# Two attention prologues run in four interleaved quarters instead of whole tensors, on one Trainium2 core

**Profile.** How to read it: one execution, slowest core, us unless ns; L and a number is a source line. 1 busy time by engine, 2 the same in 40 slices (tenths; PEclk the granted TensorE clock), 3 DMA queues, 4 the chain that set the end, 5 groups by cost and what they waited for, 6 DMA issues and landing times.

```text
span 1907.5 us, 28374 instructions
## 1 busy us (share of the span) xinstructions
PE 1517.4 (80%) x8084; PEld 655.2 (34%) x8084; DVE 1276.5 (67%) x2879; ACT 886.0 (46%) x1706; POOL 433.3 (23%) x291
## 2 busy tenths in 40 slices
PE   6666565449999999998408803999999999859999
PEld 2222222222333333332406702233333333246665
DVE  8599997548888888881521124888888888234444
ACT  3743331012777777777102202277777777712111
POOL 5389797020101001111150061010000111100000
PEclk9889899765999999999558956599999999959999
...
DMA packets 60626, 91.78 MB, mean 48 GB/s; under 512 B 13017, under 2 KB 41121, under 8 KB 60545
## 3 DMA queue, kind: packets, MB, share of 16 engines
...
q0 software_dynamic: 2048, 4.20, 1.0%
...
## 4 chain that ended last, share of the span: by engine, by line
PE 67%; DVE 20%; POOL 4%; ACT 4%; issue 3%; DMA 2%; SPq 1%; DVEq 0%; POOLq 0%; ACTq 0%
PE psum_a L978 17%; PE psum_a L960 14%; PE psum_b L948 12%; DVE arena L616 5%; DVE arena L590 4%; PE psum_a L1616 3%; PE psum_b L1616 3%; PE psum_b L353 2%; PE psum_b L1625 2%; ACT psum_a L514 2%; DVE extra L1149 2%; PE psum_a L1625 2%; POOL expert_inputs L1366 2%; POOL arena L1372 2%; PE psum_a L963 2%
## 5 line engine op out<-in xcount | busy, mean ns | idle before, releaser
L1088 ACT ACTIVATE arena<-psum_a 128x512 f32<-128x512 f32 (+3 forms) x1280 | 595.2, 537 | 199.7 <-PE psum_a L960 106.6
L1149 DVE TENSOR_REDUCE extra<-psum_b 128x1 f32<-128x512 f32 x768 | 487.1, 684 | 75.4 <-PE psum_b L948 73.7
L948 PE MATMUL psum_b<-arena 72*128 72x512 bf16 (+3 forms) x1280 | 424.6, 370 | 53.8 <-DMA arena<-k_parts 52.2
L960 PE MATMUL psum_a<-arena 75*128 75x512 bf16 (+3 forms) x1280 | 417.3, 354 | 3.7 <-ACT arena L1088 3.7
L978 PE MATMUL psum_a<-arena,extra 128*32 128x512 f32 x2560 | 344.4, 610 | 1.8 <-ACT arena L1088 1.4
L1146 DVE CUSTOM_DVE_ANT_0 extra<-psum_b,mask_q 128x512 bf16<-128x512 f32 (+3 forms) x512 | 224.6, 487 | 80.2 <-PE psum_b L948 67.4
L960 PEld LDWEIGHTS psum_a<-arena 75*128 75x128 bf16 x1280 | 118.7, 98 | 353.1 <-ACT arena L1088 285.5
L329 POOL TENSOR_TENSOR arena<-arena,extra 128x1024 f32<-128x1024 f32 x48 | 170.8, 3571 | 41.8 <-DVE arena L616 29.6
L948 PEld LDWEIGHTS psum_b<-arena 72*128 72x128 bf16 x1280 | 119.2, 100 | 173.7 <-DMA arena<-k_parts 52.5
L894 POOL TENSOR_TENSOR arena<-arena 128x512 f32<-128x512 f32 x64 | 81.7, 1277 | 414.9 <-ACT arena L1079 281.0
L1079 ACT ACTIVATE arena<-psum_a 128x512 f32<-128x512 f32 x128 | 76.5, 597 | 94.0 <-PE psum_a L978 94.0
...
## 6 DMA issues: line engine op xcount, KB each, us to landing
...
extra<-c_rows SPq DMA_DIRECT2D x32, 512.0 KB, 3.5
...
k_parts<-arena SPq DMA_DIRECT2D x10, 512.0 KB, 5.7
q_parts<-arena SPq DMA_DIRECT2D x6, 512.0 KB, 5.1
arena<-in_L_ffn_w_dram SPq DMA_DIRECT2D x24, 128.0 KB, 2.1
expert_inputs<-zeros SPq DMA_DIRECT2D x4, 512.0 KB, 6.0
```

The lines of the kernel that those rows point to most:

```text
L948: m = e.matmul(ps[:, at:at + width], s.mq[0:ROWS, b, i * P:(i + 1) * P], s.mk[0:ROWS, b, c * CW:c * CW + width], start=True, stop=True)
L960: m = e.matmul(score_bank(p)[:, at:at + width], s.ek[0:ROWS + 3, b, j * P:(j + 1) * P], s.eq[0:ROWS + 3, b, (c + 1) * CW - width:(c + 1) * ...
L1088: m = e.activation(probabilities(s, b, kind, quad, k, width), score_bank(p)[:, at:at + width], ACT.Exp)
L1149: m = e.tensor_reduce(s.mpart[:, i, c:c + 1], ps[:, at:at + length], AX.X, ALU.max)
```

**Starting point.**

| | us |
|---|---|
| median of 3 runs | 1905.84 (1904.48 to 1909.37) |
| the profiled execution, its own time | 1909.28 |
| its span | 1907.5 |
| TensorE busy | 1517.4 (80%) |
| VectorE busy | 1276.5 (67%) |
| ScalarE busy | 886.0 (46%) |
| GpSimd busy | 433.3 (23%) |

**Reference program.**

```python
x = x + _L0_attn_ref(_layernorm(x), ...)   # state-space block: conv, silu, selective scan, gate
x = x + _L0_ffn_ref(_layernorm(x), ...)    # 16-head attention, then 16 experts, top 2
x = x + _L1_attn_ref(_layernorm(x), ...)   # 16-head attention
x = x + _L1_ffn_ref(_layernorm(x), ...)    # 8 experts, top 2, and a shared one
```

**Change tried.**

- **First prologue in quarters.** TensorE takes `oi` (the product with `W_out_i`), `ot` (with `W_out_o`), the transposes `xT`, and `q`, `k`, `v` quarter by quarter, mixed: `oi` of the next quarter and `q`, `k`, `v` of the last stand around `ot` and `xT` of this one. VectorE has `gated_out`, `statistics`, `scales`, `split` and `values` per quarter; ScalarE `normalize`, `queries_keys` and `turned`.
- **Second norm from the first's variance.** The result of the first norm has mean 0 and variance v/(v+eps), so both norms are one scaling: `scale_of[0]` is 1/sqrt(v(1+eps)+eps²), `scale_of[1]` the first norm's own scale. ScalarE applies scale and shift; the residual copy `hidden` is made behind the last quarter.
- **Weights.** `ln1_w` multiplies the rows of the q, k and v weights (GpSimd), and `ln1_b` times these weights goes into their biases: a piece `att_bias` on TensorE between the last `delta` and the first `z`, a ScalarE read, and four small VectorE instructions ahead of the scan.
- **Reads.** ScalarE writes the first bf16 part straight from PSUM beside the full value, so VectorE's split is three instructions of four.
- **Stores.** SyncE stores each quarter's eight parts when split: 32 transfers of 128 KB instead of eight of 512 KB.
- **Second prologue in quarters.** As each quarter is gathered: weighting, statistics, norm, transposes, products, split, stores. The L1 weights are turned earlier.
- **Silu.** For quarters 2 and 3 it stands ahead of the previous quarter's `delta` reads.
- **Other norms.** The two norms left in `norm_dve` (ahead of the two expert stages) have their statistics written out instead of looped.

```diff
-            with e.Fori(0, NC) as c:
-                for k in range(4):
...
             for t in range(NT):
...
+                i = e.bn_stats(stats[:, t, :], src[:, t * D:(t + 1) * D])
+            dve_link(e, i)
+            for t in range(NT):
+                i = e.bn_aggr(meanvar[:, t, :], stats[:, t, :])
+            dve_link(e, i)
...
+                    ps = piece(n)
+                    for j in range(2):
+                        e.matmul(ps[:, j:j + 1], w_att[0][:, j, :], ln1_b, start=True, stop=True)
+                    e.matmul(ps[:, 2:2 + D], ln1_b_wide[:, :], w_att[0][:, 2, :], start=True, stop=True).then_inc(piece_filled, 1)
...
                 elif kind == "bc":
                     read(n, bc32[:, cols], ACT.Copy, m=32)
+                    if c + 1 < NC and c != 0:
+                        convolved(c + 1)
...
                     if m == 1:
                         act_link(e, i)
-                        if c + 1 < NC and c != 0:
-                            convolved(c + 1)
...
+            i = e.tensor_tensor(q_b_scaled, q_b, att_bias[:, 0:1], ALU.add)
+            e.tensor_tensor(k_b, k_b, att_bias[:, 1:2], ALU.add)
+            e.tensor_tensor(v_b_row, v_b_row, att_bias[:, 2:2 + D], ALU.add)
+            dve_link(e, i)
+            e.tensor_scalar(q_b_scaled, q_b_scaled, SCORE_SCALE, None, ALU.mult)
...
+            for c in range(NC):
+                cols = slice(c * CW, (c + 1) * CW)
+                e.wait_ge(s.qk_split, c + 1)
+                for i in range(3):
+                    e.dma_start(s.q_dram[:, i, :, cols], s.parts[:, 0, i, cols]).then_inc(s.parts_stored, 16)
+                for i in range(5):
+                    e.dma_start(s.k_dram[:, i, :, cols], s.parts[:, 1, i % 3, cols]).then_inc(s.parts_stored, 16)
+            e.wait_ge(s.parts_stored, 8 * NC * 16)
...
+            if s.L == 0:
+                e.wait_ge(h_scaled, 1)
+                e.tensor_tensor(tiled(hidden), tiled(hidden), wide(o_b_row), ALU.add).then_inc(h_biased, 1)
...
+            for what, c in s.order:
+                cols = slice(c * CW, (c + 1) * CW)
+                tiles = [slice(t * P, (t + 1) * P) for t in range(4)]
+                if what == "oi":
+                    e.wait_ge(yg_ready, 1 + c // 2)
+                    if c:
+                        e.wait_ge(out_ready, c)
+                    else:
+                        e.wait_ge(dBu_done, STEPS)
+                    for m in range(NM):
+                        i = accumulate(e, psum_a[:, m * CW:(m + 1) * CW], [w_out_i[:, k, m * P:(m + 1) * P] for k in range(NM)],
+                                       [gate_in[:, k, cols] for k in range(NM)])
...
+                    e.wait_ge(out_ready, c + 1)
...
+                        i = accumulate(e, psum_a[:, 2 * CW + t.start:2 * CW + t.stop], [out_i[:, c % 2, k, t] for k in range(NM)],
+                                       [w_out_o[:, k, :] for k in range(NM)])
+                elif what == "xT":
+                    e.wait_ge(chunk_normed, MAMBA_CHUNKS + NC * s.L + c + 1)
+                    if c:
...
+                        i = e.transpose(psum_a[:, 3 * CW + t.start:3 * CW + t.stop], s.xn[:, c * CW + t.start:c * CW + t.stop], ident[:, :])
+                elif what == "v":
+                    if c:
...
+                        i = e.matmul(psum_b[:, 2 * CW + t.start:2 * CW + t.stop], s.xT[:, c * CW + t.start:c * CW + t.stop], s.w[:, 2, :],
...
+                    e.wait_ge(s.xT_read, c + 1)
+                    if c:
+                        e.wait_ge(s.qkv_read, c)
...
+                    i = e.matmul(psum_b[:, n * CW:(n + 1) * CW], s.w[:, n, :], s.xT[:, cols], start=True, stop=True)
                 i.then_inc(s.filled, 1)
...
+            def normalize(c):
+                rows = 2 - s.L
+                tiles = slice(4 * c, 4 * c + 4)
+                e.wait_ge(chunk_var, MAMBA_VARS + NC * s.L + c + 1)
+                e.activation(scale_of[:, 0:rows, tiles], scale_of[:, 0:rows, tiles], ACT.Sqrt).then_inc(chunk_std, 1)
+                e.wait_ge(chunk_scaled, NC * s.L + c + 1)
+                for t in range(4 * c, 4 * c + 4):
+                    i = e.activation(s.xn[:, t * D:(t + 1) * D], s.x[:, t * D:(t + 1) * D], ACT.Identity,
+                                     scale=scale_of[:, 0, t:t + 1], bias=shift_of[:, 0, t:t + 1])
+                i.then_inc(chunk_normed, 1)
...
+            def queries_keys(c):
+                cols = slice(c * CW, (c + 1) * CW)
+                if c >= 2:
+                    e.wait_ge(s.qk_split, c - 1)
+                for n, (what, scale, bias) in enumerate((("q", SCORE_SCALE, q_b_scaled), ("k", 1.0, k_b))):
+                    e.wait_ge(s.filled, s.at[what, c])
+                    for dst in (s.full[:, c % 2, n, :], s.parts[:, n, 0, cols]):
...
+                            i = e.activation(dst, psum_b[:, n * CW:(n + 1) * CW], ACT.Identity, scale=scale, bias=bias)
...
+                i.then_inc(s.qkv_read, 1)
...
+            if s.L == 0:
+                for r in range(NC + 1):
+                    if r < NC:
+                        normalize(r)
+                    if r > 0:
+                        queries_keys(r - 1)
+                    if r < NC:
+                        turned(r)
+                for t in range(NT):
+                    i = e.activation(hidden[:, t * D:(t + 1) * D], x1[:, t * D:(t + 1) * D], ACT.Identity,
+                                     scale=scale_of[:, 1, t:t + 1], bias=shift_of[:, 1, t:t + 1])
...
+            else:
+                for c in range(NC):
+                    normalize(c)
+                    turned(c)
+                    queries_keys(c)
+                    e.wait_ge(s.filled, s.at["v", c])
+                    e.activation(s.v[:, c * CW:(c + 1) * CW], psum_b[:, 2 * CW:3 * CW], ACT.Copy).then_inc(s.v_read, 1)
...
+            def gated_out(c):
+                e.wait_ge(s.filled, s.at["oi", c])
+                e.tensor_tensor(out_i[:, c % 2, :, :], psum_a[:, 0:2 * CW].rearrange("p (m n) -> p m n", m=NM),
+                                arena[:, 5:7, c * CW:(c + 1) * CW], ALU.mult).then_inc(out_ready, 1)
...
+                    e.tensor_tensor(x1[:, cols], psum_a[:, 2 * CW:3 * CW], x_tok[:, cols], ALU.add).then_inc(x1_ready, 1)
...
+                    e.wait_ge(gathered[c], 16 * 2 * 4)
+                    for k in range(2):
+                        for t in range(4 * c, 4 * c + 4):
+                            i = e.scalar_tensor_tensor(x2[:, t * D:(t + 1) * D], got[k][:, t * D:(t + 1) * D], gates[:, t, k:k + 1],
+                                                       x2[:, t * D:(t + 1) * D], ALU.mult, ALU.add)
+                        dve_link(e, i)
...
+                for t in range(4 * c, 4 * c + 4):
+                    i = e.bn_stats(stats[:, t, :], s.x[:, t * D:(t + 1) * D])
...
+                for t in range(4 * c, 4 * c + 4):
+                    i = e.bn_aggr(meanvar[:, t, :], stats[:, t, :])
...
+                if s.L == 0:
+                    e.tensor_scalar(scale_of[:, 1, tiles], meanvar[:, tiles, 1], EPS, None, ALU.add)
+                    i = e.tensor_scalar(scale_of[:, 0, tiles], meanvar[:, tiles, 1], 1.0 + EPS, EPS * EPS, ALU.mult, ALU.add)
+                else:
+                    i = e.tensor_scalar(scale_of[:, 0, tiles], meanvar[:, tiles, 1], EPS, None, ALU.add)
+                i.then_inc(chunk_var, 1)
...
+            def scales(c):
+                tiles = slice(4 * c, 4 * c + 4)
+                e.wait_ge(chunk_std, MAMBA_VARS + NC * s.L + c + 1)
+                dve_link(e, e.reciprocal(scale_of[:, 0:2 - s.L, tiles], scale_of[:, 0:2 - s.L, tiles]))
+                for j in range(2 - s.L):
+                    i = e.scalar_tensor_tensor(shift_of[:, j, tiles], meanvar[:, tiles, 0], -1.0, scale_of[:, j, tiles], ALU.mult, ALU.mult)
+                i.then_inc(chunk_scaled, 1)
...
+            def split(c):
+                cols = slice(c * CW, (c + 1) * CW)
...
+                dve_link(e, e.tensor_tensor(s.rest, s.full[:, c % 2, :, :], s.parts[:, :, 0, cols], ALU.subtract))
+                dve_link(e, e.tensor_copy(s.parts[:, :, 1, cols], s.rest))
+                e.tensor_tensor(s.parts[:, :, 2, cols], s.rest, s.parts[:, :, 1, cols], ALU.subtract).then_inc(s.qk_split, 1)
...
+                e.wait_ge(s.filled, s.at["v", c])
+                e.tensor_tensor(tiled(s.v)[:, 4 * c:4 * c + 4, :], tiled(psum_b[:, :])[:, 8:12, :],
+                                v_b_row.unsqueeze(1).to_broadcast([P, 4, D]), ALU.add).then_inc(s.v_read, 1)
...
+                gated_out(0)
+                for r in range(NC + 1):
+                    if r < NC:
+                        statistics(r)
+                        scales(r)
+                    if r + 1 < NC:
+                        gated_out(r + 1)
+                    if r > 0:
+                        split(r - 1)
+                        values(r - 1)
+            else:
+                for c in range(NC):
```

(3 more changed lines are left out.)

239 lines of the change are left out of this document (112 added, 127 removed).

**Effect.** The kernel now needs 2.5% less time.

The changed kernel takes **1856.87 us** (median of four runs, 1856.19 to 1861.61); beside it the kernel before took 1905.16 (1899.29 to 1909.37). The ratio is **0.9745, 95% interval [0.9711, 0.9779]**: 2.5% or 48 us less, where 1854 was forecast. The spans of the two profiled executions differ by 52.8 us.

| stretch (us) | before | after | gain | forecast |
|---|---|---|---|---|
| start to the scan's first instruction | 96.39 | 89.24 | 7.15 | 6.6 |
| to the end of the last gated tensor | 233.90 | 233.50 | 0.40 | 0 |
| **first prologue**, to its first load | 89.87 | 57.09 | **32.78** | 32.9 |
| to the first product of attention 1 | 5.90 | 5.45 | 0.45 | 0 |
| attention 1, to the norm behind it | 495.34 | 493.65 | 1.69 | 0 |

A forecast was written before the change was run, and what follows sets the result against it. The chain of waits passing from engine to engine in both prologues was taken as the bound, beside Silu ahead of the scan. 6.6 + 32.9 + 8.8 + 3.4 = 51.7 us less: 1854 us against the median, range 1841 to 1874.

The forecast's parts named there:

- Silu ahead of the reads: Ahead of the scan: TensorE's bc products no longer wait for Silu and end 7.7 us earlier; 6.6 us gained in all.
- GpSimd's two new instructions stand before its first split and behind its last, where it waits: Ahead of the scan: both new GpSimd instructions fall where GpSimd waits anyway; no time was added for them.
- First prologue: From the last gated tensor to the first load: quarters cycling in 11.1 us save 28.9, stores 4.0; 32.9 us in all.
- the step that TensorE runs at half clock behind each of its two long waits: First prologue: after waits of over 2.3 us, the first ot and last q run at half clock, 3.6 us more.
- ScalarE's four scalings: Each prologue quarter: four scalings of 128 columns, between 0.22 and 0.60 us each, taken at 0.30, so 1.20.
- Stores: End of each prologue: eight issues 0.5 us apart plus landing, 6.2 us from last split to first load.
- Second prologue: From the first gathered quarter to the first load: 4.6 us saved by quarters and 4.2 by stores, 8.8 in all.
- The serial chain: Second prologue: a quarter's steps follow one another without overlap, q and k at half clock, 15.5 us a quarter.
- Statistics: Two norms ahead of the expert stages: sixteen statistics written out instead of looped, 1.7 us less each, 3.4 in all.
- (a): Rival: TensorE at half clock through the first prologue, 17.2 us a cycle instead of 11.1, 1872 us; chance 0.12.
- (b): Rival: TensorE at full clock in both prologues, 2.2 us less per second-prologue quarter, 12.4 us more gain, 1842 us; chance 0.08.
- (c): Rival: the 32 stores of each prologue queue one behind another, about 1896 us or slower, up to 1931; chance 0.05.

The follow-up runs named there:

- Experiment 3: Changed kernel with GpSimd's output-bias addition and attention-weight scaling moved from ahead of the scan to behind it: 1853.78 us, ratio 0.972.
- experiment 1: Changed kernel with Silu back behind the delta reads: 1864.4 us, ratio 0.9774; compared there with six traces whose stage before the scan is the changed kernel's.
- experiment 7: Changed kernel with eight unread TensorE products ahead of each quarter's transposes in the second prologue: 1855.07 us, ratio 0.9748.
- experiment 8: Changed kernel with twelve of the sixteen statistics in each of the two large norms back in a loop: 1863.7 us, ratio 0.9774.
- experiment 2: Changed kernel with GpSimd's memsets waiting for the last split in both prologues: 1851.86 us, ratio 0.971.
- Experiment 6: Changed kernel with stores as eight whole tensors behind the last split of each prologue, not by quarters: 1872.9 us, ratio 0.9841.

**Why the prediction was right, and where not.**

**Silu ahead of the reads, 6.6.** The mechanism was right: both waits vanish, TensorE is done 8.0 us earlier relative to `bc` 1 (7.7 forecast). On VectorE's side 2.5 of it were lost. The four small instructions cost 0.5, not 0.8. The step that failed is "GpSimd's two new instructions stand before its first split and behind its last, where it waits": behind its last split GpSimd has its addition of 4.53 us, which now starts 0.6 us ahead of VectorE's instruction and holds it for 3.8 us (2.3 before, when the addition had begun 2.1 us earlier), and the new scaling of 1.28 holds the next instruction for 0.5. Experiment 3 took both away and got 4.3 back, 3.2 against the six traces named in experiment 1. The 7.15 of the table are 5.5 from `bc` 1 on, and 1.7 from ahead of it, where nothing was changed: `bc` 1 starts at 43.06 to 44.81 us in eleven of the twelve kernels of the experiments, and at 41.58 and 41.59 in the trace after and in experiment 7. In those six traces the scan starts at 90.55 to 91.28 us, 5.1 to 5.8 earlier than before, so part of the 7.15 is luck.

**First prologue, 32.9 against 32.8.** The sum holds, with two larger errors that cancel, and smaller ones beside them. The memset's 2.3 us were not foreseen. On the other side, the step that TensorE runs at half clock behind each of its two long waits failed in one of the two: behind 2.59 us of idle time the first `ot` took 2.05, full clock, and the 1.87 put on it fell away; the last `q` and `k` ran at half (3.78), as forecast. The last `ot` also ran at half (3.62), but off the chain: it ended at 355.6, and VectorE was at a split until 356.6. ScalarE's four scalings take 1.65 us and not 1.20. The forecast weighed two rows and took the lower end by columns; the Trainium skill (ScalarE: Activation LUTs, What ACT_TABLE_LOAD costs) has about 0.28 us plus 0.83 ns a column for an activation whose bias is a pointer, an estimate of 0.39 each for 128 columns; the trace's 1.65 for four, 0.41 each, agrees. In the cycles this is made up by the reads, 2.39 for 2.76, and in the lead-in by the transposes, 0.66 for 1.12: the forecast took 1.12 for full clock, but TensorE was granted 0.50 in that row. Stores: 6.8 for 6.2.

**Second prologue, 8.8 against 2.4.** Four terms were too small: the scalings 0.45 each quarter, 1.8 in all; the cast's stall of 2.5; the stores 7.8 for 6.2, 1.6; the other 0.5 is spread. The serial chain as such was right: in the two quarters without the memset it is 15.8 and 16.1 with these terms, for 15.5. The stores' price was bounded by one issue of 0.47; here eight took 6.0 us to issue.

**What both prologues missed is one thing:** an instruction on GpSimd can hold one on VectorE. A memset on GpSimd that was off the path held a 0.17 us instruction for 2.3 and a 0.69 us cast for 2.5. The Trainium skill (SBUF — State Buffer, Who interferes with whom) has it as an exclusive lock: copies, casts and tensor_scalar of VectorE can take a pair of ports that GpSimd uses too, for the whole instruction, and an instruction with two inputs from SBUF contends only with a GpSimd one that reads. The traces agree: beside the memsets only the tensor_scalar and the cast were held, not the statistics (0.87) or the subtraction (1.23), and experiment 2 gave both back; the instruction with two inputs that took 1.73 instead of 1.23 ahead of the scan lay beside GpSimd's scaling, which reads.

**Statistics, 3.4 against 3.6.** Right as far as it goes. Left out was that a shorter norm can change the clock of the products behind it: by experiment 8 the last router's 2.5 us belong to it.

**Rivals.** (a) *Half clock through the first prologue* fell: the granted clock is 1.00 in its first two quarters. The Trainium skill's rule (TensorE: Matmul & The Clock Gate, HAM oscillation) speaks of bursts cut by waits; it bears on the last two quarters here (0.69 to 0.84) and on the whole second prologue (0.56 to 0.63). It doesn't tell these from the first window: there TensorE was busy 6.96 of 11 us, in bursts cut by waits too, at full clock. Why one fell and the other not stays open. (b) *Full clock in both* held for the first half of one. Experiment 7 confirmed the price of 2.2 us a quarter in the first, and that eight products put into the wait don't gain it. (c) *Stores one behind another* fell: eight by quarters take 6.8 to 7.8 us to landing. Experiment 6 shows the opposite danger, that of eight whole ones.

**What made up for the second prologue** was not forecast. In the last stretch, the router's 32 products took 4.50 us and 6.99 before (experiment 8); 1.7 lay ahead of `bc` 1; attention 1 and 2 came out 1.4 to 1.7 shorter, within what they vary by themselves (below). So the total of 1857 hides 6.4 us of missed gain, made up in this pair of traces by what was not forecast, in part by chance. The medians agree with the traces (48.3 and 52.8 us) only to 4.5 us.
